# SyncE's order in the first phase: next xT and the spread of the reciprocal rms before the residual's rows

### What does this kernel compute?

```python
def attn(x, ...):                       # x: (2, 2048, 256)
    h = x + mamba2(rmsnorm(x), ...)     # conv over 4 taps, chunked scan, gate, w_out
    m = square(relu(rmsnorm(h) @ w_fc)) @ w_proj
    return h + m
def ffn(x, ...):                        # ternary weights, scaled by channel
    h = silu(x @ w1.T * s1) * (x @ w2.T * s2)
    h = gelu(h @ h1.T * sh1); h = gelu(h @ h2.T * sh2)
    return h @ w3.T * s3
x = layernorm(x + attn(x)); x = layernorm(x + ffn(x))
```

### Which lines change?

In `tile`, which SyncE runs for i = 1 to 7, the load of the next xT and the two hops go ahead of the residual's load. A wait for the second hop's landing is added behind them, so that the residual's load and the weights' copy are issued only once x_rstd is in place. The last tile (no next xT) keeps its order.

```diff
                 def tile(i, at, at_x, at_xT, at_out, piece, half, next_half):
-                    load_residual(i, at)
                     if at_xT is not None:
                         load_xT(i + 1, at_xT)
                         spread_rstd(i + 1)
+                        sp.wait_ge(s_rsl, 16 * i + 16)
+                    load_residual(i, at)
                     copy_piece(piece)
                     load_half(2 * i + 1, half)
```

### What did one profiled run look like?

One profiled execution on the slowest core, in us unless ns is written; L12 is line 12 of the kernel. 1 busy time (PEld: TensorE's weight loads), 2 busy tenths in 40 slices (PEclk: granted clock), 3 DMA queues, 4 the chain that ended last, 5 costly groups with the idle time before them and its releaser, 6 DMA issues.

```text
span 1254.7 us, 19320 instructions
## 1 busy us (share of the span) xinstructions
PE 1217.8 (97%) x6570; PEld 1025.3 (82%) x6570; DVE 781.3 (62%) x1367; ACT 645.5 (51%) x1200; POOL 245.9 (20%) x215
## 2 busy tenths in 40 slices
PE   8889999999999999989999999999999999999996
PEld 7677888878787878868888888888888888888886
DVE  6887898988888888974634526236354263452623
ACT  6758787878787878766414214133241241421410
POOL 0545344343526253530000000000000000000000
PEclk9989999999999999999999999999999999999999
DMA  7211302131322231213700100001001010010000
GB/s 279 77 63 48 104 32 81 57 111 56 90 77 88 79 88 39 87 48 116 318 1 1 34 1 17 17 0 33 0 0 33 0 33 0 0 33 0 17 1 18
DMA packets 31129, 68.39 MB, mean 55 GB/s; under 512 B 3952, under 2 KB 22512, under 8 KB 29168
## 3 DMA queue, kind: packets, MB, share of 16 engines
q1 hardware_dynamic: 31088, 67.84, 15.8%
HBM read 59.43 MB, written 22.03 MB: 65 GB/s over the span
## 4 chain that ended last, share of the span: by engine, by line
issue 52%; POOL 0%; DVE 0%; POOLq 0%; DVEq 0%
POOL rsv_b L1774 0%; DVE o_sb L1844 0%; POOLq L1772 0%; DVEq L1615 0%; POOL rsv L235 0%; POOLq L434 0%
## 5 line engine op out<-in xcount | busy, mean ns | idle before, releaser
L1760 ACT ACTIVATE full<-bank,scale 128x512 f32<-128x512 f32 x128 | 88.3, 690 | 383.9 <-PE bank L1665 383.9
L1665 PE MATMUL bank<-hB_lo,h_sb 128*128 128x512 f32 x512 | 200.2, 391 | 0.0
L1665 PE MATMUL bank<-hB_hi,h_sb 128*128 128x512 f32 x512 | 199.6, 390 | 0.0
L1665 PE MATMUL bank<-hA_hi,h_sb 128*128 128x512 f32 x512 | 199.3, 389 | 0.0
L1665 PE MATMUL bank<-hA_lo,h_sb 128*128 128x512 f32 x512 | 199.2, 389 | 0.0
L1820 DVE CAST hA_hi<-full 128x512 fp32r<-128x512 f32 x64 | 27.3, 427 | 185.7 <-ACT full L1760 185.7
L1774 POOL TENSOR_TENSOR rsv_b<-mv_b,eps 128x4 f32<-128x4 f32 x8 | 10.7, 1343 | 624.3 <-DVE mv_b L187 624.3
L1665 PEld LDWEIGHTS bank<-hA_hi,h_sb 128*128 128x128 f32 x512 | 96.1, 188 | 20.1
L1665 PEld LDWEIGHTS bank<-hA_lo,h_sb 128*128 128x128 f32 x512 | 96.1, 188 | 20.0
L1665 PEld LDWEIGHTS bank<-hB_hi,h_sb 128*128 128x128 f32 x512 | 96.3, 188 | 19.1
L1665 PEld LDWEIGHTS bank<-hB_lo,h_sb 128*128 128x128 f32 x512 | 96.2, 188 | 19.0
(11 more groups left out here) (219 smaller groups left out, 3024.5 us busy)
## 6 DMA issues: line engine op xcount, KB each, us to landing
chk_xh<-w_ffn SPq DMA_DIRECT2D x16, 704.0 KB, 4.1
ffn_raw<-w_ffn SPq DMA_DIRECT2D x8, 1408.0 KB, 7.9
h_sb<-ffn_raw SPq DMA_DIRECT2D x2, 4096.0 KB, 19.7
xT<-x_t SPq DMA_DIRECT2D x8, 512.0 KB, 4.5
x_res<-x SPq DMA_DIRECT2D x8, 512.0 KB, 3.8
x_rows<-x SPq DMA_DIRECT2D x8, 512.0 KB, 3.3
x_in<-x_rows SPq DMA_DIRECT2D x8, 512.0 KB, 4.5
x_in<-x SPq DMA_DIRECT2D x7, 512.0 KB, 4.6
```

The lines of the kernel that those rows point to most:

```text
L1665: ins = pe.matmul(o, a_, b_, start=first and n == 0, stop=last and n == 1, skip_group_check=True)
L1760: nc.scalar.activation(full[:, n % FULL, :], b[:], ACT.Gelu, scale=scale[:, 1 + n // KH, n % KH:n % KH + 1]).then_inc(s_gd, 1)
```

### How fast was the old version?

| what | before |
|---|---|
| median of 3 executions | 1252.88 us (1250.45 to 1255.29) |
| profiled execution's own time | 1256.39 us |
| its span in the profile | 1254.7 us |
| TensorE busy | 1217.8 us (97%) |
| VectorE busy | 781.3 us (62%) |
| ScalarE busy | 645.5 us (51%) |
| GpSimd busy | 245.9 us (20%) |
| granted clock of TensorE, mean | 0.991 |

### Faster or slower?

New time over old: 0.9955, so close to no change.

| what | before | after |
|---|---|---|
| median of 6 executions | 1252.54 us (1250.45 to 1255.98) | 1246.49 us (1246.06 to 1251.24) |
| ratio | | 0.9955 (95% interval 0.9938 to 0.9971) |
| profiled execution's own time, and its span | 1256.39, 1254.7 us | 1246.16, 1244.5 us |
| TensorE busy | 1217.8 us | 1213.0 us |

The kernel became 5.6 us faster (3.6 to 7.8 us by the interval).

What follows compares the result with a forecast made beforehand. The prediction took TensorE to bound the kernel. Closing its gaps was to give 4.8 + 0.6 = 5.4 us, so 1252.9 - 5.4 = 1247.5 us, range 1244.0 to 1251.5.

Steps and rivals of the forecast that it cites:

- TensorE bounds the phase, and only its idle part counts: Steady first-phase tile: TensorE's rows cover 66.72 of 68 us; VectorE's 13.7 us wait in six tiles is not the gain.
- Traffic in flight slows the hops: SyncE's hops before x_rstd: without x_res and the copy sharing them, an estimated 2.5 us for the first, 3.5 for the second.
- x_rstd some 6.2 us after the first hop (at 328 in tile 4) is early enough: x_rstd comes at about 328, not 330.3; VectorE wants it at 327.7, its wait falls to tenths and TensorE's gap closes.
- What this gives is only TensorE's part: 4.8 us in four tiles: TensorE's gap at line 612, for the bank freed with yT_lo, closes: 4.8 us in four tiles, 0.3 in each of two more.
- x_res has enough slack: x_res, issued at about 328, should land by 333; line 1379 reads it at 337.2, or 336 in the new order.
- The feared landing of 9 us beside the copy: x_res takes 9.0 us beside the copy; VectorE stalls 1 to 2 us at line 1379 per tile; time about 1257 us.

### Why was the prediction right, and which of its terms was not?

The prediction was 1247.5 us, 5.4 us less than before; measured were 1246.49 us and a ratio of 0.9955, 5.6 us less. The main cause of the measured gain is the one forecast: x_rstd reaches VectorE earlier, because its two small hops (the 2 KB store to DRAM and the 256 KB load back) no longer run beside 512 KB loads and the weights' copy, and VectorE frees two PSUM banks for TensorE earlier. The numbers that show it: in tile 4 the multiply by x_rstd started 8.51 us after the first hop's issue before the change and 5.82 after; the add three operations behind it (line 1350), which frees the later of the two banks, ended at 11.74 and at 9.96; and the tile shortened from 68.38 to 66.60 us. With the copy put ahead of the hops instead, the add ended at 15.01 and the kernel became 2.3% slower.

Point by point, each step of the prediction first:

- **TensorE bounds the phase, and only its idle part counts.** Right. VectorE waited 13.7 us for x_rstd over six tiles and the time fell by 5.6. With the next xT alone issued early VectorE still waited 6.3 us, and the kernel had the same gain within the noise (ratio 0.9948, interval 0.9928 to 0.9968, against 0.9955).
- **Traffic in flight slows the hops.** Right for both hops, with the first mis-sized. From 2.98 us between their issues it fell to 1.41, where 2.5 was estimated; the second landed in 3.9 us as a median, where 3.5 was taken. Together 5.3 us, not 6.0. With the copy put ahead of the hops the first took 8.46 us. The second hop is slowed by a copy that is issued behind it (4.9 us before, 3.4 with the copy held back), so there it is sharing; whether the first hop stands behind the large transfers in the queue or shares their bandwidth, no run separates. The Trainium skill, in "DMA: Bandwidth & Descriptors", section "Anatomy of one DMA — SWDGE (gpsimd) path", puts the fixed part of a transfer issued from GpSimd at about 2.0 us, most of it the wait for the write's receipt at the memory. The 2 KB store, issued from SyncE, landed in 1.4 us here when nothing was beside it, below that figure; for this path the measurement decides.
- **x_rstd some 6.2 us after the first hop (at 328 in tile 4) is early enough.** Right, with more room than thought. VectorE was free for it 5.9 us after the first hop's issue, but a multiply that starts by about 6.7 us costs TensorE nothing: at 6.62 the add ended at 9.95, at 6.88 at 10.11, at 7.30 at 10.53. So it was enough to take away either half of the traffic. With the copy alone held back until x_rstd had landed (x_res and xT still ahead of the hops) the ratio was 0.9952, and with the order changed and nothing held back 0.9952 too. The whole change has no measured lead over its parts.
- **"What this gives is only TensorE's part: 4.8 us in four tiles", and 0.3 us in each of two more.** This is the term that was mis-sized. The printed gap of 1.23 us belongs to one bank, the one that line 612's matmul writes. TensorE lost 1.78 us in that tile: 1.49 up to that matmul and 0.3 more at out_rows (its product with w_out), which waits for the bank that the add of line 1350 frees and shows no idle time in its row. (The matmul at line 612 started 10.39 us after the first hop before, and 8.90 after the change.) The two tiles with a gap of 0.3 us lost 0.8 to 0.9 us each. Summed over the six tiles, the add ends 8.6 us earlier in the trace after than in the one before, not 5.4. With VectorE's yT_lo moved ahead of the multiply, and the transfers as before, the gap at line 612 vanished and the ratio was only 0.9979 (0.9966 to 0.9993): out_rows then waited visibly for the add of line 1350, 0.40 us in one tile. Part of that rest comes with the new order itself, as yT_lo waits about 1.5 us for ScalarE.
- **x_res has enough slack.** Right. It landed in 3.7 to 4.5 us, issued 5.5 us after the first hop; its reader shows no wait for it. The feared landing of 9 us beside the copy did not come; even with x_res and the copy both issued beside the second hop it took 7.1 us at most. The 9.0 us had been read from an x_res load at 22 us, before the tiles; in the tiles of that trace it took 3.7 to 3.8.

That the forecast time fits better than its main term is partly luck. The traces give 8.6 us over the tiles, the timed runs 5.6 (3.6 to 7.8). The two traced executions of the kernel before took 1256.39 and 1255.48 us, while its medians in three sets of runs were 1252.5, 1253.8 and 1254.8, so the traces are of executions above the middle. In those two, x_rstd comes at different times (the multiply at 7.5 to 8.5 us from the second tile on), which fits a tile time that varies from execution to execution, but no trace of a 1251 us execution exists. Whether profiling lengthens the hops stays open. The first 115 us do not hold the rest: the first trace of the kernel before is 2.9 us behind the one after the change there, at a granted clock of 0.89 from 80 to 100 us, while its second trace is 0.4 us ahead, at 1.00. For two variants the sum over tiles and the time agree better: by the ends of the add, with xT alone early 6.9 us should be gained and 6.5 were (4.0 to 9.0), and with yT_lo first 4.0 should be and 2.6 were (0.9 to 4.3).

### What carries over to other kernels?

A small transfer on a latency chain should be issued ahead of the large ones that share its DMA engines, or these held until it has landed; either alone may be enough, and the gain ends where the consumer's slack begins. The idle time printed at the bounding engine was in each of these tiles less than what it lost (1.23 printed, 1.78 lost; 0.27 printed, 0.8 lost): follow the late engine's next few operations and see whether each bank they free is picked up at once, and compare the period of a tile. Before a late wait is called cheap, look whether the gap it makes is long enough to lower TensorE's clock.

### What did the runs show of the hardware?

- The time of a 2 KB store from SyncE grew with what was in flight: 1.4 us to the dependent issue in most tiles with nothing beside it (1.95 at most), 1.6 to 2.8 with one 512 KB load issued 2.3 us earlier, 2.9 to 3.8 with two such loads, and 7.0 to 8.5 with a 1408 KB copy from DRAM to DRAM as well. In the first tile, where the loads were issued closer to the store, it took 3.4 us behind one and 4.7 to 5.1 behind two.
- After 4.5 us without a matmul TensorE's granted clock was 0.50 for about 6 us (2.3 us lost). In the same run it fell to 0.50 also after its shortest gap, 3.31 us. After the gap of 1.23 us in tile 4 of the first trace it stayed at 1.00. In the second trace of the same kernel it fell to 0.50 at 126 us, after a stretch in which TensorE was busy for 0.67 of 2 us; that tile lasted 1.4 us more than its transfers explain.
- The multiply of xT by x_rstd took 1.23 us where it came late and 1.78 us where it came early. In the second case it starts at 321.39, while GpSimd works on u:

```profile
321.04 1.05 POOL L1163 TENSOR_TENSOR u<-xt,sm 128x512 f32<-128x512 f32 x1 [0.44 <-ACT xt L894]
```

The Trainium skill, "SBUF — State Buffer", section "SBUF: two separate sides", says that an operation of VectorE with two inputs in SBUF and one of GpSimd that reads SBUF exclude each other at a shared pair of ports, and that whichever starts first keeps it. By an estimate from that rule and these rows the multiply could begin at 322.09 and would end at 323.32; it ended at 323.17, so the trace nearly agrees. The other traces bear it out: of 48 such multiplies in the eight traces the seven that began while GpSimd worked on u took 1.60 to 1.78 us, and the 41 others 1.22 to 1.23. The 0.55 us cost nothing here, since they fell into the slack.
